# The beginning of a fused attention kernel: order of the first loads, layer-norm form, V's bias, shared copies

## The diff under test

Wk is requested when x block 1 is in (before: block 6), and x blocks 4 to 7 when slab 3 of Wk is in (before: at once). The normalisation is (x - mean) * (1/std) in one operation, without the product of mean and 1/std. V's bias comes as one row, is spread over 128 partitions by two fp32 products with a row of ones and copied from PSUM by ScalarE; before, one DMA spread it. The constants come in two parts, the identity first and the features' weights behind Wv. Tile 1's four transposed blocks are copied two by VectorE and two by ScalarE; before, all four by ScalarE.

```diff
         @blk.sync
         def _(sp):
+            sp.dma_start(bvrow, d_bv).then_inc(bv_in, 16)
             for c in range(8):
+                if c == 4:
+                    sp.dma_start(cst128[:], d_cst128).then_inc(c128_in, 16)
+                    sp.wait_ge(wk_in[3], 16)
                 sp.dma_start(xt[c // 4][:, c % 4, :], d_x[128 * c:128 * (c + 1), :]).then_inc(x_first[c], 16)
-            sp.dma_start(cst128[:], d_cst128).then_inc(c128_in, 16)
-            sp.wait_ge(wk_in[7], 16)
-            sp.dma_start(bvb[:], d_bv.partition_broadcast(128)).then_inc(bvb_in, 16)
             sp.wait_ge(wv_in[7], 16)
...
         @blk.gpsimd
         def _(gp):
-            gp.dma_start(cstb[:], d_cstb).then_inc(cstb_in, 16)
-            gp.wait_ge(x_first[6], 16)
+            gp.dma_start(idn, d_cstb[:, 512:640]).then_inc(idn_in, 16)
+            gp.wait_ge(x_first[1], 16)
             for dc in range(8):
                 gp.dma_start(W1[:, dc, :], d_wk[128 * dc:128 * (dc + 1), :]).then_inc(wk_in[dc], 16)
             for dc in range(8):
                 gp.dma_start(W2[:, dc, :], d_wv[128 * dc:128 * (dc + 1), :]).then_inc(wv_in[dc], 16)
+            gp.dma_start(cstb[:, 0:512], d_cstb[:, 0:512]).then_inc(cstb_in, 16)
...
+            gp.wait_ge(bvb_mm, 1)
             for h in range(3):
                 ffn_half(h)
...
                 if g == 0:
                     te.wait_ge(v0_out, 1)
-                    te.wait_ge(tr0_out, 8)
+                    te.wait_ge(tr1_dve, 2)
+                    te.wait_ge(tr1_act, 2)
...
                 if u == 0:
                     te.wait_ge(v0_out, 6)
+                    te.wait_ge(cstb_in, 16)
...
-            te.wait_ge(cstb_in, 16)
+
+            te.wait_ge(bv_in, 16)
+            te.wait_ge(consts_set, 4)
+            for i in range(2):
+                mm = te.matmul(pM[:, i, :], ones[:], bvrow[:, 512 * i:512 * (i + 1)], start=True, stop=True)
+            mm.then_inc(bvb_mm, 1)
+            te.wait_ge(idn_in, 16)
             for c in range(4):
                 first_trans(c)
 
             te.wait_ge(tr0_out, 4)
             for dc in range(8):
                 te.wait_ge(wk_in[dc], 16)
+                if dc == 0:
+                    te.wait_ge(bvb_set, 1)
...
                         if kp < 4:
-                            te.wait_ge(tr0_out, 4 + kp + 1)
+                            te.wait_ge(tr1_act if kp % 2 else tr1_dve, kp // 2 + 1)
...
             def first_norm(c):
                 n, tc = c // 4, c % 4
                 ve.wait_ge(rstd_done, c + 1)
                 ve.wait_ge(mv_done, c + 1)
-                ve.scalar_tensor_tensor(nmr[n][:, tc:tc + 1], mv[n][:, tc, 0:1], -1.0, rstd[n][:, tc:tc + 1],
-                                        ALU.mult, ALU.mult).then_inc(nmr_done, 1)
-                ve.wait_ge(nmr_done, c + 1)
-                ve.tensor_scalar(tokn[n][:, tc, :], xt[n][:, tc, :], rstd[n][:, tc:tc + 1], nmr[n][:, tc:tc + 1],
-                                 ALU.mult, ALU.add).then_inc(xn_ready, 1)
+                ve.tensor_scalar(tokn[n][:, tc, :], xt[n][:, tc, :], mv[n][:, tc, 0:1], rstd[n][:, tc:tc + 1],
+                                 ALU.subtract, ALU.mult).then_inc(xn_ready, 1)
...
             ve.memset(eps[:], 1e-5).then_inc(consts_set, 1)
+            ve.memset(ones[:], 1.0).then_inc(consts_set, 1)
...
             for p in (0, 2, 4, 6):
                 k0_part(p)
-            ve.wait_ge(bvb_in, 16)
-            ve.wait_ge(consts_set, 4)
+            for c in (4, 6):
+                ve.wait_ge(tr0_mm, c + 1)
+                ve.tensor_copy(xnT[1][:, :, 128 * (c - 4):128 * (c - 3)],
+                               tbank[c % 4].rearrange("p (c t) -> p c t", c=8)).then_inc(tr1_dve, 1)
+            ve.wait_ge(bvb_set, 1)
+            ve.wait_ge(consts_set, 5)
             for i in range(8):
                 v0_part(i)
...
             ac.wait_ge(consts_set, 1)
             ac.activation(tload[:], eps[:], AF.Exp)
+            ac.wait_ge(bvb_mm, 1)
+            ac.copy(bvb[:], pM[:].rearrange("p a t -> p (a t)")).then_inc(bvb_set, 1)
             first_inv_std(0)
...
-            for c in range(4, 8):
+            for c in (5, 7):
                 first_trans_out(c)
```

More of the change, by code:

```diff
@@ L92, in build_nc @@
         osb = sb("osb", [128, 3, T], F32)
+        bvrow = osb[0:1, 0:2, :].rearrange("p a t -> p (a t)")
         bvb = sb("bvb", [128, D], F32)
@@ L103, in build_nc @@
         rstd = [sb(f"rstd{i}", [128, 4], F32) for i in range(2)]
-        nmr = [sb(f"nmr{i}", [128, 4], F32) for i in range(2)]
+        ones = sb("ones", [1, 128], F32)
         den = sb("den", [128, 8], F32)
@@ L125, in build_nc @@
         cst32_in = sem("cst32_in")
-        bvb_in = sem("bvb_in")
+        bv_in = sem("bv_in")
+        bvb_set = sem("bvb_set")
         wk_in = [sem(f"wk_in{i}") for i in range(8)]
@@ L143, in build_nc @@
         rstd_done = sem("rstd_done")
-        nmr_done = sem("nmr_done")
+        bvb_mm = sem("bvb_mm")
+        tr1_dve = sem("tr1_dve")
+        tr1_act = sem("tr1_act")
+        idn_in = sem("idn_in")
         xn_ready = sem("xn_ready")
@@ L504, in aggr @@
                 if n >= 2 and tc == 0:
-                    ve.wait_ge(nmr_done, 4 * (n - 1) if n < 4 else n + 5)
+                    ve.wait_ge(xn_ready, 4 * (n - 1))
                 ve.bn_aggr(mv[n % 2][:, tc, :], bst[n % 2][:, tc, :, :]).then_inc(mv_done, 1)
@@ L511, in first_norm @@
                 ve.wait_ge(mv_done, c + 1)
-                ve.scalar_tensor_tensor(nmr[n][:, tc:tc + 1], mv[n][:, tc, 0:1], -1.0, rstd[n][:, tc:tc + 1],
-                                        ALU.mult, ALU.mult).then_inc(nmr_done, 1)
-                ve.wait_ge(nmr_done, c + 1)
-                ve.tensor_scalar(tokn[n][:, tc, :], xt[n][:, tc, :], rstd[n][:, tc:tc + 1], nmr[n][:, tc:tc + 1],
-                                 ALU.mult, ALU.add).then_inc(xn_ready, 1)
[L518 to L523, removed]
+                ve.tensor_scalar(tokn[n][:, tc, :], xt[n][:, tc, :], mv[n][:, tc, 0:1], rstd[n][:, tc:tc + 1],
+                                 ALU.subtract, ALU.mult).then_inc(xn_ready, 1)
             def normalise(n, tc):
                 if tc == 0:
-                    ve.wait_ge(nmr_done, n + 7)
+                    ve.wait_ge(rstd_done, n + 7)
+                    ve.wait_ge(mv_done, 4 * (n + 1))
                     if n == 2:
@@ L533, in normalise @@
                         ve.wait_ge(xn_st[(n - 1) % 2], 64 * ((n - 1) // 2 + 1))
-                ve.tensor_scalar(tok[:, tc, :], xt[n % 2][:, tc, :], rstd[n % 2][:, tc:tc + 1],
-                                 nmr[n % 2][:, tc:tc + 1], ALU.mult, ALU.add).then_inc(xn_ready, 1)
+                ve.tensor_scalar(tok[:, tc, :], xt[n % 2][:, tc, :], mv[n % 2][:, tc, 0:1],
+                                 rstd[n % 2][:, tc:tc + 1], ALU.subtract, ALU.mult).then_inc(xn_ready, 1)
             def norm_part(t, p):
@@ L544, in norm_part @@
                             aggr(2, tc)
-                    if p == 4:
-                        negmean(2)
                     if p in (4, 5):
@@ L557, in norm_part @@
                     n, first = t + 1, 3 if t == 2 else 0
-                    if n < NT and p == first:
-                        negmean(n)
                     if n < NT and first <= p < first + 2:
@@ L728, in first_trans_out @@
                 ac.copy(xnT[n][:, :, 128 * tc:128 * (tc + 1)],
-                        tbank[tc].rearrange("p (c t) -> p c t", c=8)).then_inc(tr0_out, 1)
+                        tbank[tc].rearrange("p (c t) -> p c t", c=8)).then_inc(tr1_act if n else tr0_out, 1)
             def inv_std(n):
```

## The computation

```python
def _layernorm(x, axis=-1, eps=1e-5):
    m = jnp.mean(x, axis=axis, keepdims=True)
    v = jnp.var(x, axis=axis, keepdims=True)
    return (x - m) / jnp.sqrt(v + eps)
...
    B, N, DIM = (2, 4096, 1024)      # x itself is (8, 8192, 1024)
    H, DH, F = (16, 64, 256)
    q = (x @ Wq + bq).reshape(b, n, H, DH)
    k = (x @ Wk + bk).reshape(b, n, H, DH)
    v = (x @ Wv + bv).reshape(b, n, H, DH)
    q_prime = jnp.exp(jnp.einsum('bnhd,df->bnhf', q, wq_feat))
    k_prime = jnp.exp(jnp.einsum('bnhd,df->bnhf', k, wk_feat))
    k_sum = k_prime.sum(axis=1)
    D_inv = 1.0 / (jnp.einsum('bnhf,bhf->bnh', q_prime, k_sum) + 1e-06)
    context = jnp.einsum('bnhf,bnhd->bhfd', k_prime, v)
    out = jnp.einsum('bnhf,bhfd,bnh->bnhd', q_prime, context, D_inv)
    return out.reshape(b, n, H * DH) @ Wproj + bproj
...
    base = jnp.einsum('bsd,od->bso', x, W) + b
    correction = jnp.einsum('bsr,or->bso', jnp.einsum('bsd,dr->bsr', x, V_r), C)
...
    xn = _layernorm(x, axis=-1)
    x = x + attn(xn) + ffn(xn)
```

## The kernel as it stood

| | before |
|---|---|
| median time | 1486.59 us (1486.58 to 1655.68, 3 runs) |
| the profiled execution: time | 1480.9 us |
| its span, slowest core | 1479.3 us (all cores 1474.8 to 1479.3) |
| TensorE busy | 1443.7 us (98%) |
| VectorE busy | 740.5 us (50%) |
| ScalarE busy | 550.1 us (37%) |
| granted TensorE clock | 0.997 to 0.999 of full |
| the chain that ended last | PE 94%, DMA 2%, issue 1% |

### One profiled run, no edit

One profiled execution on the slowest core, in us unless ns is written; L12 is line 12 of the kernel. 1 busy time (PEld: TensorE's weight loads), 2 busy tenths in 40 slices (PEclk: granted clock), 3 DMA queues, 4 the chain that ended last, 5 costly groups with the idle time before them and its releaser, 6 DMA issues.

```text
span 1479.3 us, 32136 instructions; the slowest of 8 cores (1474.8 to 1479.3 us)
## 1 busy us (share of the span) xinstructions
PE 1443.7 (98%) x11392; PEld 732.4 (50%) x11392; DVE 740.5 (50%) x1622; ACT 550.1 (37%) x1082; POOL 53.6 (4%) x84
## 2 busy tenths in 40 slices
PE   4999999999999999998999999999999999999999
PEld 2455555555555555444444444444444444444554
DVE  5466666666655553335444444444444444444442
ACT  2344444444444444444233233332333323323440
POOL 4000000000100000100000000000000000000000
PEclk9999999999999999999999999999999999999999
DMA  9947445544844434590076337347426624631331
GB/s 187 262 118 191 126 128 129 129 129 122 171 115 115 115 67 78 67 163 16 36 129 97 90 107 120 67 107 122 99 68 128 129 60 106 129 94 44 108 115 71
DMA packets 176441, 164.78 MB, mean 111 GB/s; under 512 B 129824, under 2 KB 129952, under 8 KB 176288
## 3 DMA queue, kind: packets, MB, share of 16 engines
q1 hardware_dynamic: 154272, 86.55, 26.5%
q0 software_dynamic: 22016, 76.19, 21.5%
HBM read 90.00 MB, written 50.33 MB: 95 GB/s over the span
## 4 chain that ended last, share of the span: by engine, by line
PE 94%; DMA 2%; issue 1%; SPq 1%; DVE 1%; ACT 1%; DVEq 0%; ACTq 0%; POOLq 0%
PE pM L305 15%; PE pM L282 15%; PE pM L315 14%; PE pM L327 14%; PE pM L294 14%; PE pF L343 5%; PE pF L392 5%; PE pC L367 4%; PE pC L407 4%; PE pF L419 2%; DMA outT<-osb 1%; DMA xt<-x 1%; SPq L207 1%; PE pF L439 1%; PE pF L455 0%
## 5 line engine op out<-in xcount | busy, mean ns | idle before, releaser
L779 ACT ACTIVATE fp<-pF 128x512 bf16<-128x512 f32 x512 | 264.4, 604 | 527.2 <-PE pF L392 527.2
L768 ACT ACTIVATE fp<-pF 128x512 bf16<-128x512 f32 x512 | 264.4, 604 | 304.0 <-PE pF L343 304.0
L327 PE MATMUL pM<-W 128*128 128x512 bf16 x1024 | 241.9, 379 | 0.0
L282 PE MATMUL pM<-xnT,W 128*128 128x512 bf16 x960 | 228.0, 380 | 0.3 <-DVE kt L586 0.3
L294 PE MATMUL pM<-W,xnT 128*128 128x512 bf16 x960 | 226.8, 379 | 0.0
L305 PE MATMUL pM<-xnT,W 128*128 128x512 bf16 x832 | 198.5, 383 | 0.0
L315 PE MATMUL pM<-xnT,W 128*128 128x512 bf16 x832 | 196.6, 379 | 0.0
L670 DVE SCALAR_TENSOR_TENSOR osb<-pM,bsum,xt 128x512 f32<-128x512 f32 x128 | 96.1, 751 | 182.3 <-PE pM L327 175.8
L586 DVE TENSOR_SCALAR kt<-pM,cst_sb 128x512 bf16<-128x512 f32 x120 | 90.1, 751 | 175.0 <-PE pM L282 174.9
L624 DVE TENSOR_SCALAR kt<-pM,cst_sb 128x512 bf16<-128x512 f32 x128 | 96.1, 751 | 116.7 <-PE pM L305 98.3
L294 PEld LDWEIGHTS pM<-W,xnT 128*128 128x128 bf16 x960 | 94.0, 98 | 113.2 <-issue 0.3
(11 more groups left out here) (80 smaller groups left out, 852.3 us busy)
## 6 DMA issues: line engine op xcount, KB each, us to landing
xt<-xT POOLq DMA_DIRECT2D x16, 2048.0 KB, 17.3
outT<-osb SPq DMA_DIRECT2D x128, 256.0 KB, 2.1
xt<-x POOLq DMA_DIRECT2D x14, 2048.0 KB, 8.6
xn_scratch<-tok SPq DMA_DIRECT2D x60, 256.0 KB, 3.3
xt<-x SPq DMA_DIRECT2D x8, 512.0 KB, 10.7
osb<-wffnT POOLq DMA_DIRECT2D x16, 256.0 KB, 4.2
W<-wk POOLq DMA_DIRECT2D x8, 256.0 KB, 9.6
W<-wv POOLq DMA_DIRECT2D x8, 256.0 KB, 20.9
```

Of the source, the lines that this page charges most:

```text
L282: mm = te.matmul(bank(g), W1[:, dc, 128 * p:128 * (p + 1)], xnT[t % 4][:, dc, :], start=(dc == 0), stop=(dc == 7))
L327: mm = te.matmul(bank(g), W1[:, hc, 128 * p:128 * (p + 1)], yT[s % 2][:, hc, :], start=False, stop=(hc == 7))
L768: ac.activation(fp[u % 2][:, korder[k], :], pF[:, korder[k], :], AF.Exp).then_inc(kexp_done, 1)
L779: ac.activation(fp[u % 2][:, qorder[k], :], pF[:, qorder[k], :], AF.Exp).then_inc(qexp_done, 1)
```

## Expected

TensorE is fed without a break from about 60 us, so only the first K start and tile 0's K-to-V pause count: +7.4 - 1.5 = +5.9 us, say +5.5, giving 1492 us, range 1485 to 1498.

## On the chip

New time over old: 1.0043, so close to no change.

| | before | after |
|---|---|---|
| median time | 1486.59 us | 1494.39 us |
| the profiled execution: time | 1480.9 us | 1492.89 us |
| its span, slowest core | 1479.3 us | 1491.3 us |
| mean span of the 8 cores | 1476.7 us | 1485.8 us |
| TensorE busy | 1443.7 us | 1449.0 us |

The ratio of the times is 1.0043, 95% interval 1.0026 to 1.006: 6.4 us slower (0.0043 x 1486.6), within 2%, but clear of the measurement's uncertainty. The medians are over all 21 executions of each kernel; the ratio and its interval leave out the three slow ones before and the four after (1533 to 1732 us; in those after, the cores of one die show a lower granted clock).

The account below looks back on a forecast made before the run.

Parts of the forecast that it names:

- main reason: Before the steady stage: VectorE takes block 4's statistics before normalising block 3, and block 4 is requested only after Wk's fourth slab.
- the late K start: Tile 0's first K product, behind block 4's late load, was to start near 30.5 us, 7.4 us later than before.
- the shared copies: Tile 1's four copies, split two each between VectorE and ScalarE, hold V's product up less: about 1.5 us goes.
- The bias products: Products for V's bias on TensorE, said to run while TensorE is idle.
- the new normalisation: VectorE: dropped product (0.27 us a block) hidden behind block 4's wait; as slowdown risk, 2 us per tile, 1522 us, slower 0.02.
- the feature weights behind Wv: Features' weights, loaded later, were said to have until 60 us.
- late blocks of later tiles: x of tiles 2 and 3 coming late: alternative slowdown risk, 2 us in each of 15 tiles, 1522 us; slower 0.02.

## Looking back

### Why the prediction was right

The prediction was a small slowdown, 1492 us in a range of 1485 to 1498, within 2% of before. The time came out at 1494.39 us, ratio 1.0043 (1.0026 to 1.006). Direction, size and main reason held. Two terms of the sum, the late K start and the shared copies, were each too small and partly cancelled: that the total came out so close is in part luck.

**The main cause.** In VectorE's program the statistics of block c stand ahead of the normalisation of block c-1, so the last block of tile 0 waits for the first of tile 1, which the change requests only when slab 3 of Wk is in. The first K product moved from 22.8 to 33.6 us (mean of the cores), with VectorE idle for 13.1 us on block 4, the first of tile 1 (slowest core). Removing nothing but the wait for slab 3 from the changed kernel moved the K start to 20.9 us and the time to 0.9951 of before; putting only the new order of the loads into the kernel before made it 1.0088. That is shown, and not only argued.

**The late K start was priced too low.** The prediction said that the first K product would start 7.4 us later, and it was 10.9 (mean of the cores, as the times below). Three links of the term were too short. The fourth slab of Wk was put at 18.7 us and landed at 19.9 (20.6 on the slowest core): its request was put at 8.4 and went out at 9.5, the first slab then took 5.3 us and not 5.0, and the next three came 1.7 us apart, as estimated. Block 4 was given 7.2 us beside Wk, for which no row of before stood, and took 8.6 (8.1 on the slowest core). From its landing to the K start it was 5.1 us (28.5 to 33.6), not 4.6. The last 0.3 us are the start before, 22.8 us and not the 23.1 of the one core that was read. The Trainium skill, "DMA: Bandwidth & Descriptors", section "Queues, rings and completion order", says that each DMA engine goes round its queues packet by packet; the trace agrees in so far as the block that the prediction put at 5.5 us alone took 8.1 on the slowest core beside the queue that carried Wk and Wv, and the turns of the packets are not shown by any row here.

**The copies gave back more than was said.** The prediction said that splitting tile 1's four copies between two engines gives 1.5 us, and the stretch from the first V product to the steady stage got 3.2 us shorter (17.5 to 14.3). With the four copies put back on ScalarE it was 17.6 us again. TensorE's wait of 2 us in V's first products was counted in part. What followed it was not: the granted clock fell to 0.50 on seven of eight cores, which cost those about 1.6 us more (17.6 to 17.9 us of stretch against 16.1 on the core where it stayed full). The rows that the prediction read were those of the slowest core, the one core on which it did not fall.

**What was said to cost nothing cost nothing.** The bias products, the new normalisation and the feature weights behind Wv, kept together with the shared copies under the old order of loads, made 0.9976 (0.996 to 0.9991), with K and V starting at 22.5 and 40.7 us as before (22.8 and 40.7). The two fp32 products take 3.75 us from 2.88 us on, while TensorE has nothing else. The steady stage was not slowed, neither by the new normalisation nor by late blocks of later tiles: from its first K product to its last it took 551.6 us before (58.19 to 609.77, mean of the cores) and 551.7 after (65.49 to 617.16).

**The sum.** +10.9 and -3.2 make +7.7; +7.3 was measured at the start of the steady stage, as V began 10.5 and not 10.9 us later, and +6.4 (3.9 to 8.9) in the time. The prediction had +7.4 and -1.5, which is +5.9, and took +5.5.

### What to carry to other kernels

When a load is moved back, look in the program of the engine that reads it for what stands behind the reader. Before a load is held back to make room for another, ask whether the held one is on a chain: with Wk early and x not held the kernel was 0.5% faster than before, with x held 0.4% slower, the shared copies and the rest being the same in both. The early Wk alone, x not held, brought the steady stage 2.1 us forward. Read more than the slowest core before sizing a gain; a pause may cost some cores more than its length.

### What the runs showed of the hardware

- A wait of TensorE of 2 us, in two pieces of 1.45 and 0.54 us with products between, was followed by a granted clock of 0.50 for about 3 to 4 us, on 7 of 8 cores before, again on 7 of 8 with the copies put back on ScalarE, and on 7 of 8 with nothing but the new order of the loads. One core of each did not fall though its wait was the same. The Trainium skill, "TensorE: Matmul & The Clock Gate", section "Part 1: The HAM clock gate", describes a gate with a half and a full state set by how busy the engine has recently been; the trace agrees on the two levels and on the order, wait first and fall after it.
- The same copy of 128x1024 bf16 from PSUM takes 0.68 us on VectorE and 1.01 to 1.06 us on ScalarE.
- The slowest core is not always the one that starts last. After the change core 5 began its steady stage at 66.4 us and core 3 at 67.5, yet core 5 spanned 1491.3 us and core 3 1486.5. The waits of TensorE, core 5, from 90 us on (engine, line <- what it waited for: us in total, times, longest):

```profile
PE pC L377 <- issue: 4.9, 1, 4.9
```

A single pause of 4.9 us, up to 639.2 us, with no releaser in the profile; the granted clock is 0.50 behind it, from 638 to 642 us. Cores 0 and 7 have one of 3.2 and 3.3 us, and before, the longest of this kind was 2.4 us. What they are stays open. Such a pause moves the time of one execution by most of what this change does, so the marks of all cores settle the cause better than single times do.
